# Expert stage: order of the weight requests in the DMA queue, and output accumulators copied out per bank

**Profile.** How to read it: one execution, slowest core, us unless ns; L and a number is a source line. 1 busy time by engine, 2 the same in 40 slices (tenths; PEclk the granted TensorE clock), 3 DMA queues, 4 the chain that set the end, 5 groups by cost and what they waited for, 6 DMA issues and landing times.

```text
span 1727.4 us, 24867 instructions
## 1 busy us (share of the span) xinstructions
PE 1306.7 (76%) x7919; PEld 835.7 (48%) x7919; DVE 1225.2 (71%) x2591; ACT 812.5 (47%) x1324; POOL 228.3 (13%) x240
## 2 busy tenths in 40 slices
PE   2578887886444378988988569999999999976670
PEld 1245454553224334434434316777677677665560
DVE  6888888887878755555555697767767867854547
ACT  1156656664322248888888404334343433423440
POOL 3600000000011100000000121011021011201530
PEclk9999999998557569999999879999999999988895
DMA  6000000000000023333333000000000000000200
GB/s 185 1 1 1 1 1 0 0 0 0 0 0 0 9 84 116 115 115 115 136 124 120 0 0 1 1 1 0 0 0 0 0 0 0 0 1 0 73 24 24
DMA packets 29221, 54.09 MB, mean 31 GB/s; under 512 B 3597, under 2 KB 21306, under 8 KB 25082
## 3 DMA queue, kind: packets, MB, share of 16 engines
q1 hardware_dynamic: 29178, 53.56, 9.1%
HBM read 52.21 MB, written 1.31 MB: 31 GB/s over the span
## 4 chain that ended last, share of the span: by engine, by line
PE 43%; DVE 21%; issue 17%; DMA 7%; ACT 6%; POOL 3%; SPq 2%; DVEq 0%; POOLq 0%; ACTq 0%
PE psum L1850 10%; DMA e_wn<-in_L_ffn_w 7%; PE psum L1795 2%; PE psum L1831 2%; PE psum L1832 2%; PE psum L1415 2%; DVE l_QA L518 2%; PE psum L1808 2%; PE psum L1784 2%; PE psum L1785 2%; POOL rstd L375 2%; PE psum L1404 1%; PE psum L1402 1%; PE psum L1403 1%; PE psum L825 1%
## 5 line engine op out<-in xcount | busy, mean ns | idle before, releaser
L375 POOL TENSOR_TENSOR rstd<-ve,mhalf 128x2 f32<-128x2 f32 (+3 forms) x58 | 55.6, 958 | 1414.0 <-DVE ve L366 1414.0
L518 DVE TENSOR_REDUCE l_QA<-psum 128x1 f16<-128x512 f32 x288 | 190.5, 686 | 34.7 <-PE psum L751 34.3
L1738 ACT ACTIVATE l_PT<-psum 128x512 f32<-128x512 f32 x192 | 112.0, 596 | 189.7 <-PE psum L1832 188.6
L1850 PEld LDWEIGHTS psum<-l_V,l_PT 128*128 128x128 f32 x1536 | 176.6, 192 | 7.8 <-issue 3.8
L1850 PE MATMUL psum<-l_V,l_PT 128*128 128x65 f32 x1536 | 177.7, 273 | 0.0
L634 ACT ACTIVATE l_PT<-psum 128x1024 f32<-128x1024 f32 x128 | 131.7, 1029 | 92.0 <-PE psum L809 91.6
L751 PE MATMUL psum<-l_KT,l_QT 128*128 128x512 f16 x288 | 114.2, 399 | 55.2 <-DVE l_QA L518 47.0
L1490 DVE SCALAR_TENSOR_TENSOR e_a<-e_v,e_cg 128x512 f32<-128x512 f32 x128 | 88.6, 692 | 86.3 <-ACT e_v L1457 86.3
L1635 DVE TENSOR_REDUCE l_nm<-psum 128x1 f32<-128x768 f32 x144 | 130.1, 949 | 26.8 <-PE psum L1809 24.5
L1482 DVE SCALAR_TENSOR_TENSOR e_cg<-e_fg,e_C 128x512 f32<-128x512 f32 x128 | 88.6, 692 | 66.8 <-ACT e_fg L1450 59.8
L1415 PE MATMUL psum<-e_a,e_wT 128*128 128x512 f32 x258 | 132.5, 596 | 0.0
(11 more groups left out here) (388 smaller groups left out, 2605.5 us busy)
## 6 DMA issues: line engine op xcount, KB each, us to landing
e_C<-comb_rows SPq DMA_DIRECT2D x32, 1024.0 KB, 4.7
e_wn<-in_L_ffn_w SPq DMA_DIRECT2D x33, 128.0 KB, 4.3
l_m<-in_mask_Bx1xSxS_if SPq DMA_DIRECT2D x8, 512.0 KB, 3.5
e_wn<-in_L_ffn_w SPq DMA_DIRECT2D x33, 64.0 KB, 4.2
padb<-in_mask_BxS_ik SPq DMA_DIRECT2D x1, 1024.0 KB
out<-X SPq DMA_DIRECT2D x2, 512.0 KB, 3.2
X<-in_x SPq DMA_DIRECT2D x1, 896.0 KB, 11.4
Wkv<-in_L_xattn_Wkv SPq DMA_DIRECT2D x1, 512.0 KB
```

What stands on the lines that cost most here:

```text
L518: dve.tensor_reduce(QA[:, u, n % QT, n // QT, NEGMAX:NEGMAX + 1], bk(4 + n % 2), AX.X, ALU.max, negate=True).then_inc(S["l0_max"], 1)
L1738: act.activation(PT2[:, h % 2, 2 * k:2 * k + 2, :], bk(n % 2).rearrange("p (k q) -> p k q", q=SQ), ACT.Exp).then_inc(S["l2_P"], 1)
L1850: ins = pe.matmul(bk(2 + c % 2)[:, at:at + HD2 + 1], PT2[:, h % 2, t, j * P:(j + 1) * P], V2[:, u, t, h, :], start=(t == 0), stop=(t == KB ...
```

**Starting point.**

- median of 3 runs: 1736.74 us (1735.42 to 1739.73)
- the profiled execution: 1729.2 us, span 1727.4 us
- TensorE matmul / VectorE / ScalarE busy: 76% / 71% / 47%
- output matmul, L1415, one pass: min / median / max: 592 / 592 / 1061 ns
- expert output matmuls, L1415, first to last start: 635.8 to 964.6 us
- weights, L1356 and L1357: issue to landing, median: 4.3 and 4.2 us, 128 and 64 KB
- gate row, L1360: issue to landing, median: 4.7 us, 1024 KB

**Task.**

```python
def _swiglu(h):
    glu = jnp.minimum(h[..., ::2], LIMIT)
    lin = jnp.clip(h[..., 1::2], -LIMIT, LIMIT)
    return glu * jax.nn.sigmoid(ALPHA * glu) * (lin + 1.0)
...
t = _rmsnorm(x, norm_scale)
g = t @ gate_w.T + gate_b
tf = t.reshape(-1, H)                                   # 2048 x 128
vals, idx = jax.lax.top_k(g.reshape(-1, E), K)          # E = 32, K = 4
w = jax.nn.softmax(vals, axis=-1)
combine = jnp.zeros((T, E), dtype=tf.dtype).at[jnp.arange(T)[:, None], idx].add(w)
h1 = jnp.einsum('th,efh->tef', tf, w1) + b1             # w1: 32 x 256 x 128
h = _swiglu(h1)
hw = h * combine[:, :, None]
out = jnp.einsum('tef,ehf->th', hw, w2) + combine @ b2  # w2: 32 x 128 x 128
return x + out.reshape(B, S, H)
```

**Patch.** The weights of expert e+3 are requested as soon as the transposes of e+1 have read the buffer they go to; the gate row of e+2 is requested when the last `e1_cg` of e is written, as before, but after the weights of e+3 in program order. At the end of the stage, copy, transposes and adds run bank by bank, each with its own semaphore count.

```diff
--- before.py
+++ after.py
@@ -1359,6 +1359,9 @@
             def spread(u, row):
                 sp.dma_start(e1_C[:, u, :], row.broadcast_to([P, B * SQ])).then_inc(S[f"e1_C{u}"], 16)
 
+            def load_row(u, e):
+                load(u, w1_d[bass.ds(e, 1)].rearrange("a f r h -> (a f) r h"), w2_d[bass.ds(e, 1)].rearrange("a h f -> (a h) f"))
+
             for u in range(2):
                 load(u, w1_d[u], w2_d[u])
             for i in range(B // G1):
@@ -1367,15 +1370,19 @@
             sp.wait_ge(S["e1_cd"], 16 * (B // G1))
             for u in range(2):
                 spread(u, comb_d[u:u + 1, :])
-            with sp.Fori(0, E1 // 2 - 1) as i:
-                for u in range(2):
+            sp.wait_ge(S["e1_wt"], 1)
+            load(0, w1_d[2], w2_d[2])
+            with sp.Fori(0, E1 // 2 - 2) as i:
+                for u in range(2):
+                    sp.wait_ge(S["e1_wt"], 2 * i + u + 2)
+                    load_row(1 - u, 2 * i + u + 3)
                     sp.wait_ge(S["e1_cg"], NCH * (2 * i + u + 1))
                     spread(u, comb_d[bass.ds(2 * i + 2 + u, 1), :])
-                    sp.wait_ge(S["e1_wt"], 2 * i + u + 1)
-                    load(u, w1_d[bass.ds(2 * i + 2 + u, 1)].rearrange("a f r h -> (a f) r h"),
-                         w2_d[bass.ds(2 * i + 2 + u, 1)].rearrange("a h f -> (a h) f"))
-            sp.wait_ge(S["e1_wt"], E1 - 1)
-            load(0, w1_d[0], w2_d[0])
+            for e in (E1 - 4, E1 - 3):
+                sp.wait_ge(S["e1_wt"], e + 2)
+                load((e + 3) % 2, w1_d[(e + 3) % E1], w2_d[(e + 3) % E1])
+                sp.wait_ge(S["e1_cg"], NCH * (e + 1))
+                spread(e % 2, comb_d[e + 2:e + 3, :])
 
         def e1b_tensor(pe):
             pe.wait_ge(S["e1_combT"], B // G1)
@@ -1427,10 +1434,11 @@
                         pe.wait_ge(S["e1_wl"], 2 * i + 2)
                         flip(i + 1, 0)
             outer(E1 // 2 - 1, UNITS - 1)
-            pe.wait_ge(S["e1_oT"], 1)
-            for t in range(B * QT):
-                ins = pe.transpose(psum[:, 4 + t // 4, (t % 4) * P:(t % 4 + 1) * P], e1_oT[:, t * P:(t + 1) * P], ident[:])
-            ins.then_inc(S["e1_y"], 1)
+            for c in range(NCH):
+                pe.wait_ge(S["e1_oT"], c + 1)
+                for t in range(4 * c, 4 * c + 4):
+                    ins = pe.transpose(bk(4 + c)[:, (t % 4) * P:(t % 4 + 1) * P], e1_oT[:, t * P:(t + 1) * P], ident[:])
+                ins.then_inc(S["e1_y"], 1)
 
         def e1b_scalar(act):
             act.preload_act_table(ACT.Gelu_apprx_sigmoid)
@@ -1459,8 +1467,9 @@
                         weights(i, 1)
                     if n == 5:
                         weights(i + 1, 0)
-            act.wait_ge(S["e1_out"], E1 * NCH + 1)
-            act.activation(e1_oT[:], bk(0, 4).rearrange("p a n -> p (a n)"), ACT.Copy).then_inc(S["e1_oT"], 1)
+            for c in range(NCH):
+                act.wait_ge(S["e1_out"], (E1 - 1) * NCH + c + 2)
+                act.activation(e1_oT[:, c * CH:(c + 1) * CH], bk(c), ACT.Copy).then_inc(S["e1_oT"], 1)
 
         def e1b_vector(dve):
             def weights(i, u):
@@ -1489,9 +1498,9 @@
                     dve.wait_ge(S["e1_v"], done)
                     dve.scalar_tensor_tensor(e1_a[:, n % NA, :], e1_v[:, k, :], 1.0 - LIMIT, e1_cg[:, k, :], ALU.add,
                                              ALU.mult).then_inc(S["e1_a"], 1)
-            dve.wait_ge(S["e1_y"], 1)
             x = X[:].rearrange("p t d -> p (t d)")
             for k in range(4):
+                dve.wait_ge(S["e1_y"], k + 1)
                 ins = dve.tensor_tensor(x[:, k * 512:(k + 1) * 512], bk(4 + k), x[:, k * 512:(k + 1) * 512], ALU.add)
             ins.then_inc(S["e1_x"], 1)
             dve.wait_ge(S["e1_x"], 1)
```

**Effect.** Change in run time: -2.7%.

| | before | after |
|---|---|---|
| median | 1736.08 us (1725.55 to 1739.73, 4 runs) | 1688.03 us (1685.01 to 1688.67, 4 runs) |
| ratio after / before, 95% interval | | 0.9729 (0.9686 to 0.9773) |
| span of the profiled execution | 1727.4 us | 1683.2 us |

The kernel is 2.7% faster; the medians differ by 48.05 us, the spans by 44.2 us. In the kernel after, the transposes of weights are L1395 and L1396 (L1388 and L1389 before), the output matmul is L1422 (L1415), the adds are L1504 (L1495).

The account below looks back on a forecast made before the run. The prediction took TensorE's in-order stream, stopped once per expert for late weights, as the bound. 30 x 1.47 = 44 us plus 3 us at the stage's end made 1736.7 - 47 = 1690 us, range 1683 to 1699.

Parts of the forecast that it names:

- The size of a stop: Expert loop, TensorE: by output-matmul spacing an expert takes 8.94 us instead of 10.41, 1.47 us saved for each of 30.
- All of it on the path: Expert loop: all 44 us lie on the path, since TensorE, ScalarE and VectorE stall together.
- No new wait for the gate rows: Expert loop: gate rows keep their trigger and 4.7 us landing, some 9 us until read, so no new wait.
- Why the weights were late: Expert loop: late request behind 1 MB of gate weights; requesting a whole expert or more ahead saves 1.47 us an expert.
- The end of the stage: End of the stage: with copies bank by bank the adds end near 968.4 instead of 971.63, saving about 3 us.
- The clock: Expert loop: denser stream costs TensorE its clock, 57 us over eight experts, ending at 1747 us; chance of slower 0.02.
- sum of 47 us: Whole kernel: 44 us for 30 stops plus 3 us for the end of the stage, off 1736.7 us.

**Why the prediction was right.**

The prediction was 1690 us in a range of 1683 to 1699 us; 1688.03 us was measured. The main cause of the gain is that TensorE no longer stops once per expert, at 30 of the 32 experts, for weights that landed too late. With the new order of requests alone, the kernel took 1688.5 us where the kernel before took 1730.6 us on the same chip.

- **The size of a stop.** It was read from the spacing of the output matmuls, 3.95 us for a unit with a stop and 2.48 us for the one unit without, 1.47 us an expert. The spacing after the change is 2.48 us and an expert takes 8.94 us as forecast. The idle time on the matmul queue, 1.2 us a stop, would have given 36 us; measured over the whole stage it is 42.7 us, 1.42 us an expert. The spacing was the better ruler. Idle time is counted only from the end that the profile gives to the output matmul, 1.02 us after its start, while without a stop the transposes start 0.86 us after it. These 0.16 us, and 0.06 us more from the transposes to the next output matmul, are what the idle time leaves out. The sampled stop had 1.25 us of idle time against a mean of 1.20 us, which is why 1.47 us an expert came out as 1.42 us.
- **All of it on the path.** TensorE's busy time in a stretch of 260 us went from 229.63 to 260.00 us. The 42.7 us by which the stage became shorter came out in the whole kernel, which took 42.1 us less with the new order of requests alone.
- **No new wait for the gate rows.** The prediction held that the rows of gate weights, whose trigger stayed, wouldn't become the new wait. VectorE waited once for a gate row, 4.1 us before and 4.4 us after, both at the start of the stage.
- **Why the weights were late.** The prediction named both the late request and the 1 MB row of gate weights ahead of it in the queue, and put the saving down to the request a whole expert ahead. The lead wasn't needed. With the two requests only exchanged at the old moment, the weights landed in 2.0 instead of 4.3 us and the kernel took 1689.22 us; with the request one expert earlier but behind the row, they still took 4.2 us and the kernel took 1689.62 us. Each is enough alone, since the landing missed its use by little over 1 us. The forecast time didn't depend on which it was, since either way the stop goes to zero.
- **The end of the stage.** 3 us were forecast for copying the four accumulator banks one by one instead of in one copy. The traces show 3.5 us (14.26 to 10.76 us from the last transposes to the end of the adds), and that part alone took 1727.08 us against 1730.6 us, 3.5 us less.
- **The clock.** The strongest way to a slower end that the prediction named was a denser stream that loses the clock. The granted clock was 1.00 in the stretch of 260 us before and after, with the matmul queue busy for all of it after.
- **What was not in the sum.** The part of the kernel behind the stage took 758.5 us instead of 755.8 us in the profiled executions, with the same instructions. It took 758.5 and 758.6 us in the two other kernels that request the weights an expert early, and 756.5 and 756.9 us in the two that don't (the two requests only exchanged; only the end of the stage changed). Between 675 and 700 us behind the stage, in a later feed-forward stage, the granted clock was 0.86 in the first three and 0.95 to 0.97 in the others and the kernel before. That is one execution each, and why the clock falls there stays open.
- **What was luck.** The sum of 47 us lies close to the 48.05 us between the medians, but the spans differ by 44.2 us: 42.7 us for the stops and 3.5 us for the end of the stage, where 44 and 3 us were forecast, 0.8 us from an earlier start of the stage, and 2.7 us lost behind it, of which the sum knew nothing. The kernel before also took 1736.08 us in one set of runs and 1730.6 us in the other, on which the two parts gave 42.1 and 3.5 us. The mechanism is shown; the last 1 or 2 us of agreement are not.

**What to carry to other kernels.**

A transfer that is small and due soon doesn't belong behind a large one that is due late, in one queue, unless it is requested early enough: look at how long before its use each lands, and order the queue by that. Price a stop by the spacing of the same instruction with and without it, where the trace has both, and not by the idle time of one engine. Once the weights land in time, more lead brings nothing: 1.6 us to spare, with the requests exchanged, gave 1689.22 us, and a request an expert earlier gave 1688.5 us.

**What the runs showed of the hardware.**

In one DMA queue, the weight transfers of 128 and 64 KB took 4.3 and 4.2 us behind a row of 1024 KB (kernel before) and 2.0 and 1.8 us ahead of it (the two requests exchanged), while the row's landing hardly changed (4.7 and 4.6 us). I had held it possible that the row, issued 0.5 us later, would slow the transfer ahead of it by taking its share of the DMA engines. It didn't show in the median of 2.0 us for 128 KB, against 2.1 us in the kernel after, where the weights go out with no row right behind them.
